# Two picks of block 1 among block 0's products, layer terms four to a batch, and TensorE's last block inside its loop

## What was changed

TensorE's block 1 is written out and its loop runs blocks 2 to 7. Block 1's first two picks are cut into chunks and dealt among block 0's product batches; in all other blocks the first pick stands at the block's start. The layer terms are dealt four to each of the first six batches, in the last block too, and layer 3 follows the last batch at once. ScalarE's and VectorE's orders are adapted; VectorE compares block 1's first two tables ahead of the weights' low parts, and in the loop the third table ahead after the layer-3 chain.

```diff
+        AHEAD = 2
+        NEXT_CHUNKS = [0, 2, 2, 2, 2, 2, 3, 3]
+        SHARES = [4, 4, 4, 4, 4, 4, 0, 0]
...
@@ sync: loads of the ids of block 1's tables 0 and 1 come forward
+            early_idb(1, range(1))
             row = 0
             for i in (NU, NU + 1):
...
+            early_idb(1, range(1, AHEAD))
             i = NU + 2
...
             def block_transfers(b):
-                early_idb(b + 1)
+                early_idb(b + 1, range(AHEAD if early(b, 1) else 0, IDB))
...
@@ tensor
-            def one_block(b):
+            def one_block(b, picked):
                 behind = not early(b, 1)
-                share = 1 if last_block(b) else (L1_TERMS + L2_TERMS) // (2 * TL * GU)
-
-                for j in range(1, STEPS):
+
+                for j in range(STEPS):
                     if j in TURNS:
                         transpose_rows(b, *TURNS[j])
-                    pick_rows(b, j)
+                    if j >= picked:
+                        pick_rows(b, j)
                 if behind:
                     wait_for_layer1(b - 1)
+                dealt = 0
                 for n in range(2 * TL * GU):
                     if n in (2, 3):
                         transpose_rows(b, 1, n)
                     if behind:
-                        mlp_terms(b - 1, share * n, share)
+                        mlp_terms(b - 1, dealt, SHARES[n])
+                        dealt += SHARES[n]
+                    else:
+                        for c in range(sum(NEXT_CHUNKS[:n]), sum(NEXT_CHUNKS[:n + 1])):
+                            pick_chunks(b + 1, c // 8, c % 8, 1)
                     products(b, n // (2 * GU), n // 2 % GU, n % 2)
-                if last_block(b):
-                    mlp_terms(b - 1, share * 2 * TL * GU, L1_TERMS + L2_TERMS - share * 2 * TL * GU)
-                else:
-                    pick_rows(b + 1, 0)
                 if behind:
                     layer3(b - 1)
-            pick_rows(0, 0)
-            one_block(0)
+            one_block(0, 0)
             pe.wait_ge(weights_loaded, 2 * 16)
-            with pe.Fori(1, NB - 1) as b:
-                one_block(b)
-            one_block(NB - 1)
+            one_block(1, AHEAD)
+            with pe.Fori(2, NB) as b:
+                one_block(b, 0)
...
@@ scalar, finish(b): for b > 0 the order is now
+                relu1(b - 1, 0), relu1(b - 1, 1), copy_products(b, 0, 0), copy_transposed(b, 1, 2),
+                relu1(b - 1, 2), copy_transposed(b, 1, 3), relu1(b - 1, 3), copy_products(b, 0, 1),
+                round_dense(b), relu2(b - 1), copy_products(b, 1, 0), copy_products(b, 1, 1)
...
@@ vector
             dense_rest(0)
+            for j in range(AHEAD):
+                compare_table(1, j)
             for part in range(W_UNITS):
                 weight_lo(part)
...
-            for j in range(SLOTS):
+            for j in range(AHEAD, SLOTS):
                 compare_table(1, j)
...
-                for j in range(SLOTS) if ahead else ():
-                    compare_table(b + 1, j)
-                    h1_rest(b - 1, j)
-                for o in range(SLOTS if ahead else 0, L1_UNITS):
-                    h1_rest(b - 1, o)
+                h1_rest(b - 1, 0)
+                if ahead:
+                    compare_table(b + 1, 0)
+                h1_rest(b - 1, 1)
+                h1_rest(b - 1, 2)
+                if ahead:
+                    compare_table(b + 1, 1)
+                h1_rest(b - 1, 3)
                 dense_rest(b)
                 layer3_terms(b - 1)
+                if ahead:
+                    compare_table(b + 1, 2)
```

More of the change, by code:

```diff
@@ L269, in _, with early_idb @@
                     load_idb(0, i)
+            def early_idb(b, tables_):
+                for j in tables_:
+                    sp.wait_ge(onehot_ready, (b - 1) * NU + UNITS_UPTO[NT - IDB + j])
+                    load_idb(b, j)
+            early_idb(1, range(1))
             row = 0
@@ L310, in read_z @@
                         load_z(sp, k)
[L312 to L316, removed]
             def late_idb(b, tables_):
@@ L379, in _, with pick_chunks @@
         def _(pe):
[L380 to L390, removed]
+            def pick_chunks(b, j, first, n):
+                if first == 0:
+                    if j == 0 and not early(b, 1):
+                        pe.wait_ge(picked_copied, b * PAIR)
+                    if j % 2 == 0 and j >= 4:
+                        pe.wait_ge(picked_copied, b * PAIR + j // 2 - 1)
+                    if early(b, 1):
+                        pe.wait_ge(hi_ready, UNITS_UPTO[j])
+                        pe.wait_ge(lo_ready, LO_UPTO[UNITS_UPTO[j] - 1])
                 out = ring_m[(j // 2) % 2][:, (j % 2) * C:(j % 2 + 1) * C]
-                for i, (unit, c, n) in enumerate(TABLE_UNITS):
+                for i, (unit, c, m) in enumerate(TABLE_UNITS):
                     if unit != j:
                         continue
-                    pe.wait_ge(onehot_ready, b * NU + i + 1)
                     chosen = unit_slots(i)
-                    for k in range(c, c + n):
+                    for k in range(max(c, first), min(c + m, first + n)):
+                        if k == c:
+                            pe.wait_ge(onehot_ready, b * NU + i + 1)
                         nc.tensor.matmul(out, tab_hi[0:ROWS, FIRST[j] + k, :], chosen[:, k - c, :], start=(k == 0), stop=False)
@@ L400, in pick_rows @@
                                                 start=False, stop=(k == CHUNKS[j] - 1))
-                    last.then_inc(onehot_used, 1)
+                        if k == c + m - 1:
+                            last.then_inc(onehot_used, 1)
+            def pick_rows(b, j):
+                pick_chunks(b, j, 0, CHUNKS[j])
             def transpose_rows(b, t, u):
@@ L660, in finish @@
                     relu1(b - 1, 0)
+                    relu1(b - 1, 1)
+                if behind:
+                    copy_products(b, 0, 0)
                 copy_transposed(b, 1, 2)
-                copy_products(b, 0, 0)
+                if behind:
+                    relu1(b - 1, 2)
+                else:
+                    copy_products(b, 0, 0)
                 copy_transposed(b, 1, 3)
                 if behind:
-                    relu1(b - 1, 1)
-                    relu1(b - 1, 2)
+                    relu1(b - 1, 3)
                 copy_products(b, 0, 1)
                 if behind:
-                    relu1(b - 1, 3)
                     round_dense(b)
+                    relu2(b - 1)
                 copy_products(b, 1, 0)
-                if behind:
-                    relu2(b - 1)
                 copy_products(b, 1, 1)
+                if last_block(b):
+                    last_transfers(b)
                 if behind:
@@ L688, in last_z @@
                 load_z(act, ZC - 1)
[L690 to L705, removed]
             for i in range(NU):
@@ L723, in _ @@
                 step(NB - 1, j)
-            finish_last(NB - 1)
+            finish(NB - 1)
+            last_z(NB - 1)
             for o in range(L1_UNITS):
```

## The computation

```python
e = stack([tbl_f[ids[:, f]] for f in range(26)], axis=1)   # 2048 x 26 x 128
c = concatenate([e, r_dense_x[:, None, :]], axis=1)         # 2048 x 27 x 128
z = einsum('bfd,bgd->bfg', c, c)[:, TRIU_I, TRIU_J]         # 351 pairs each
h = concatenate([z, r_dense_x], axis=1)
h = maximum(h @ W_top1 + b_top1, 0)                         # 479 -> 512
h = maximum(h @ W_top2 + b_top2, 0)                         # 512 -> 256
y = h @ W_top3
```

## Where the time went without the edit

| what | us |
|---|---|
| median of three runs (lowest, highest) | 364.52 (363.01, 365.18) |
| the profiled execution's own time | 365.15 |
| its span | 363.1 |
| TensorE matmuls busy, all | 328.8 |
| stretch 3 to 43 (block 0's picks): TensorE busy, DMA share | 25.09 of 40.00, 0.99 |
| stretch 43 to 61 (block 0's products): TensorE busy, granted clock | 11.81 of 18.00, 0.77 |
| stretch 61 to 64.2 (block 1's first pick): granted clock | 0.68 |
| stretch 144.5 to 184.6 (one block of the loop): TensorE busy | 39.91 of 40.10 |
| stretch 324 to 344 (block 7's products): TensorE busy | 16.26 of 20.00 |
| stretch 344.4 to 345.4: DMA share | 0.38 |
| stretch 345.4 to 346.4: DMA share | 0.00 |

### Profiler output for the unedited kernel

The page is one execution under the profiler, slowest core; times in us unless marked ns, Lnnn a source line. Parts: engine busy times, 40 slices in busy tenths (PEclk is TensorE's granted clock), DMA queues, the critical chain, the costliest instruction groups (busy, mean ns, idle before and its releaser), DMA issues.

```text
span 363.1 us, 14398 instructions
## 1 busy us (share of the span) xinstructions
PE 328.8 (91%) x6258; PEld 310.8 (86%) x6258; DVE 236.7 (65%) x217; ACT 141.6 (39%) x307; POOL 244.6 (67%) x264
## 2 busy tenths in 40 slices
PE   0786757999999999999999999999999999998777
PEld 0786646999999998999899998999999999997765
DVE  4899774895469664985489564976389545940131
ACT  3779451343334333343343333343334233333212
POOL 6777777777777777777777777777777777750000
PEclk9999995999999999999999999999999999999989
DMA  6999744753446533684357533763265434811410
GB/s 178 261 260 263 223 102 115 166 153 81 99 111 158 113 79 95 160 131 95 90 142 140 105 83 105 170 125 83 79 146 138 112 87 111 156 44 32 59 40 0
DMA packets 53929, 44.42 MB, mean 122 GB/s; under 512 B 33235, under 2 KB 48080, under 8 KB 53906
## 3 DMA queue, kind: packets, MB, share of 16 engines
q1 hardware_dynamic: 44100, 26.98, 33.5%
q0 software_dynamic: 8192, 16.79, 18.3%
q10 hardware_dynamic: 1614, 0.31, 0.5%
HBM read 38.08 MB, written 5.98 MB: 121 GB/s over the span
## 4 chain that ended last, share of the span: by engine, by line
PE 84%; DVE 8%; issue 4%; DMA 2%; ACT 1%; SPq 1%; ACTq 0%
PE ring_m L398 20%; PE ring_m L399 19%; PE gram L430 14%; PE ring_t L410 8%; PE ring_m L437 5%; DVE onehot L743 5%; PE ring_m L439 4%; PE ring_m L438 4%; DVE tab_lo L792 3%; PE mlp L437 3%; PE mlp L438 2%; PE mlp L439 2%; DMA stage<-in_tbl 2%; SPq L254 0%; PE ring_t L437 0%
## 5 line engine op out<-in xcount | busy, mean ns | idle before, releaser
L358 POOL DMA_INDIRECT rows<-in_tbl,ids_all x256 | 243.7, 952 | 79.1 <-issue 76.2
L743 DVE TENSOR_TENSOR onehot<-idb,numbers 125x2048 fp32r<-125x2048 int32 (+1 forms) x88 | 184.8, 2135 | 30.6 <-PE ring_m L399 28.0
L398 PE MATMUL ring_m<-onehot,tab_hi 125*128 125x256 f32 x656 | 167.8, 294 | 17.2 <-DVE tab_lo L792 12.2
L399 PE MATMUL ring_m<-onehot,tab_lo 125*128 125x256 f32 x656 | 162.7, 286 | 0.0
L398 PEld LDWEIGHTS ring_m<-onehot,tab_hi 125*128 125x128 f32 x656 | 127.8, 195 | 18.8 <-issue 18.6
L399 PEld LDWEIGHTS ring_m<-onehot,tab_lo 125*128 125x128 f32 x656 | 128.1, 195 | 0.1
L564 ACT COPY et<-ring_t 128x512 f32<-128x512 f32 x64 | 42.0, 659 | 63.3 <-PE ring_t L410 61.5
L430 PE MATMUL gram<-et 128*27 128x27 f32 x4096 | 55.5, 197 | 9.8 <-issue 9.6
L430 PEld LDWEIGHTS gram<-et 128*27 128x27 f32 x4096 | 46.6, 110 | 20.6 <-issue 11.6
L558 ACT COPY et<-ring_m 128x256 f32<-128x256 f32 x80 | 27.8, 408 | 50.9 <-PE ring_m L399 50.9
L770 DVE SCALAR_TENSOR_TENSOR h_lo<-ring_m,h_hi 128x256 fp32r<-128x256 f32 x30 | 12.6, 423 | 50.4 <-ACT h_hi L624 50.4
(11 more groups left out here) (71 smaller groups left out, 249.9 us busy)
## 6 DMA issues: line engine op xcount, KB each, us to landing
idb<-in_col_ids SPq DMA_DIRECT2D x80, 128.0 KB
scratch<-zc SPq DMA_DIRECT2D x28, 182.2 KB
stage<-in_tbl SPq DMA_DIRECT2D x10, 448.0 KB
rows<-in_tbl,ids_all POOLq DMA_INDIRECT x256
z<-scratch SPq DMA_DIRECT2D x16, 117.0 KB
dense_x<-in_r_dense_x SPq DMA_DIRECT2D x8, 128.0 KB
stage<-in_W_top SPq DMA_DIRECT2D x3, 256.0 KB
z<-scratch SPq DMA_DIRECT2D x7, 104.0 KB
```

The costliest lines, as they stand in the source:

```text
L358: pool.indirect_dma_start(out=rows[:, t, k, :], out_offset=None, in_=tables[f], in_offset=bass.IndirectOffsetOnAxis(ap=ids_all[:, b, t, k: ...
L398: nc.tensor.matmul(out, tab_hi[0:ROWS, FIRST[j] + k, :], chosen[:, k - c, :], start=(k == 0), stop=False)
L399: last = nc.tensor.matmul(out, tab_lo[0:ROWS, FIRST[j] + k, :], chosen[:, k - c, :], start=False, stop=(k == CHUNKS[j] - 1))
L743: nc.vector.tensor_tensor(unit_slots(i).rearrange("p n (s r) -> p n s r", r=WIDE), ids, row, ALU.is_equal).then_inc(onehot_ready, 1)
```

## On the chip

Change in run time: +2.8%.

The changed kernel takes 373.9 us (median of four runs, 372.3 to 377.5) against 363.99 us for the kernel before (363.0 to 365.2); the ratio is 1.0276, with a 95% interval of 1.0228 to 1.0324. The prediction said 366.5 us, in a range that ended at 369.3. In the profiled executions the span grows from 363.1 to 373.2 us. Ratios leave out disturbed runs, over 1.5% longer than the fastest of the same kernel: one of the four with the last block as before, and three of the four with z behind the tenth compare, which therefore has no ratio.

The account below looks back on a forecast made before the run. TensorE was taken to bound the loop. The terms, -2.4 + 5 x 0.75 + 1.65 - 0.5, gave +2.5 us, stated as +2 because some layer-3 wait may hide better: 366.5 us, range 363.3 to 369.3.

Parts of the forecast that it names:

- Layer 3 would stand 1.2 us in each block: Loop, after the last layer-2 product: two product batches fill 1.65 of 3.03 us, so TensorE stands about 1.2 us per block.
- the 0.74 it used: Loop: time taken for one product batch, 0.74 us, two of them filling the time before layer 3.
- the 0.46 us that two layer turns fewer were to give back: Loop: six layer turns in place of eight give back some 0.46 us per block, at 0.23 for the switch.
- Blocks 2 to 6 would lose 3.75 us: Loop blocks: net +0.75 us each, entered in the sum as 5 x 0.75.
- Two picks off block 1, net -2.4 us over blocks 0 and 1: Blocks 0 and 1: picks fit into block 0's instruction waits, -3.2 us net, -2.4 with block 1's 0.75.
- 1.5 forecast: Block 0: the dealt picks' own instructions lengthen a stretch that lacks instructions, +1.5 us.
- The last block and the end, +1.15 us: Last block and end: z loads start later, +1.65 us, and dense terms run ahead of z, -0.5.
- 43.35 us from block 7's first pick to the loads of z: Last block before the change: loads of z start 43.35 us after the first pick, against 45.0 us afterwards.
- 5.7 forecast: End: the z loads start some 5.7 us behind the last products, 7.0 us before.
- 1.65 forecast: End: z loads start 45.0 us after the block's first pick against 43.35, +1.65 us.
- the -0.5 for what follows them: End, after the z loads start: dense terms run ahead of z, -0.5 us.

## Looking back

### Why the prediction was wrong

The prediction had the right direction and was 7 us short. Set against the traces, which differ by 10.1 us where its sum was 2.5, it missed 4.8 us in blocks 0 and 1, 1.0 in blocks 2 to 6, and 1.8 in the last block and the end. The main cause of the measured slowdown is the new dealing of the layer terms, four ahead of each of six batches, together with the orders of ScalarE and VectorE and the place of layer 3 that belong to it. Shown: with three terms ahead of each of eight batches, the old orders and layer 3 behind the next block's first pick, all else of the change kept, the kernel took 368.4 us, 1.0072 times the kernel before, against 1.0276 with the whole change. That is about 2.0 points, some 7 of the 10 us. The rest, 0.7%, belongs to the dealt picks and the last block together; in that run's trace 3.1 of 4.0 us lie in the last block and the end. Which part of the dealing and the orders costs how much was not separated. The figures by block below are from one profiled execution of each kernel, and blocks of the same code differed by up to 1.8 us between two executions.

- *Layer 3 would stand 1.2 us in each block.* Wrong. The prediction counted two product batches behind the last layer-2 term; the terms stand ahead of their batch, so it is three, and behind each other they took 0.98 us each (192 records in 2.95 us) instead of the 0.74 it used. They fill the 3.1 us, and layer 3 waited 1.0 us in the whole run. An undisturbed block of the changed loop took 40.23 us, before 40.17, so the 0.46 us that two layer turns fewer were to give back did not show either.
- *Blocks 2 to 6 would lose 3.75 us.* They lost 4.8, but not so; that the two sums are near is luck. Blocks 2 and 3 lost 3.0: block 2, the loop's first pass, 2.0 with 2.0 us of waits for instructions (0.49 + 1.55; idle time with no other engine to wait for) in the batches without terms, and block 3 1.0, with 3.4 us at half clock at its start. In the three other traces that keep this dealing, each with one other thing changed, the two blocks lost 3.4 to 4.5 us, and with three terms each and the old orders 0.1. Blocks 4 to 6 lost 1.8. There the third compare, now behind the layer-3 chain, held the sync engine's stores, ids and z back: behind blocks 3 to 6 the stores started 3.0 to 3.6 us after the products, 0.9 before. With that compare ahead of the chain blocks 4 to 6 came back to 40.1 to 40.2 us and the kernel to 371.3 us, 1.0228, whose interval (1.0185 to 1.0272) overlaps that of the change. But in two other traces with stores as late these blocks lost only 0.7 and 0.8, so what the late stores cost is not sized better than some 0.7 to 1.8 us. The prediction did not follow the sync engine's queue at all. How much the waits for instructions cost by themselves was not shown alone: spreading the terms but keeping the late compare made the kernel slower still, 384.2 us, with the stores 5.2 us behind the products.
- *Two picks off block 1, net -2.4 us over blocks 0 and 1.* This step failed by most: measured +2.4. Block 0 grew by 2.14 us (1.5 forecast), although its granted clock over the stretch 43 to 61 was 1.00, 0.77 before. Block 1, 3.9 us shorter in work, was 0.26 longer: it waited 1.42 us for the tenth table's compare, which stands behind z in VectorE's order, ran 3.4 us at half clock after it, and waited 1.71 us for instructions. z comes by a round trip through memory that starts when block 0's products end and takes 16 us, and a block 1 with less work reaches it sooner. The half clock there is in part chance: with nothing but the last block written out as before, blocks 0 and 1 had the same code and the same wait, but block 1 stayed at full clock behind it and took 39.51 us, and the two blocks lost 0.6 instead of 2.4. Neither trace has the forecast gain of 2.4. Without the dealt picks block 1's products ended at 104.64 us, with them at 104.53 and 102.74 in these two traces, and in the kernel before at 102.13. With z behind that compare block 1 fell from 41.35 to 38.66 us in the trace, but blocks 2 and 3 took 1.5 us more, and block 3 ended at 185.94 us, no sooner to speak of than the 185.95 with the last block as before.
- *The last block and the end, +1.15 us.* In the traces it is +1.93 and +0.99, 2.9 together. The prediction counted 43.35 us from block 7's first pick to the loads of z; the trace before has 43.94 (302.34 to 346.28). The loads start 6.4 us behind the products, 5.7 forecast, and, counted from block 6's last product, 1.4 us later than before (1.65 forecast). What failed is the -0.5 for what follows them: it took 18.3 us, 16.9 before, as TensorE stands 8.1 us for z and does z's layer terms at half clock until 365.7. That wait is the longest of the trace and not the main cause: with the last block written out as before it was gone and the kernel took 374.1 us, 1.0267, with waits for instructions (4.4 us in that block) and for layer 3 (2.6 us) in its place.

On the waits for instructions the Trainium skill, Runtime: NRT & Kernel Launch (Instruction fetch mechanics), says that an engine's instructions come in blocks of 256, fetched while the one before runs. The trace agrees in size: in block 0 before, two such waits each came 127 matmul records after the one before (123 and 127 of them products), and each record has a weight load of its own.

### What to carry to other kernels

Work taken off the head of a stage is a gain only until the next arrival: before moving it, read from the chain of waits when the slowest round trip (store, load, rounding, in-order compare) of the stage before comes back. An operation put behind a chain on one engine also delays whatever another queue was waiting for it to release; follow that queue's order to its end. The longest wait of a trace need not be what a change cost: compare equal work, block by block, before naming a cause, and in more than one execution, since here a block of the same code took 41.35 us in one and 39.51 in another.

### What the runs showed of the hardware

A loop's code may or may not stay loaded. In the changed kernel, with block 1 written out, TensorE's loop went back without a wait above 0.2 us at its head and the queue that carries instructions moved 18 packets; with the same loop starting one block earlier, and without the dealt picks ahead of it, that queue moved 39 packets, TensorE waited 4.2 to 4.6 us at the head of every other pass, and the kernel took 404.2 us. That the packets are the loop's code loaded again is a reading; what decides it was not tried.

The half clock did not follow from a wait's length alone: the granted clock fell to 0.5 after a wait of 1.42 us at 81.45 in the changed kernel, and stayed at 1.00 after one of 1.41 us at the same place, in the same code, with the last block written out as before, and after one of 1.40 us there with three terms in each batch. At the end of block 1 it was the other way round: it stayed at 1.00 after a wait of 1.71 us in the changed kernel and fell to 0.5 after one of 1.51 us with the last block as before.
